# Repeated TensorE matmuls of an audio tower read at the full 128 by 128 shape

### What does this kernel compute?

```python
# front end: frames of 100 samples, hop 160
power = |rfft(frames * window)|**2            # 51 bins
h = (log(power @ mel.T + 1e-6) @ dct.T) @ w_proj + b_proj        # 40 mel bands, 13 coefficients, 192
# attention 0: 64 queries, the other tokens are keys and values
y = layernorm(h); q, k = y[:, :64], y[:, 64:]
o = softmax(q @ k.T / 4) @ k
h = h + concat([transpose(o).reshape(64, 192) @ proj_w.T + proj_b, k])
# experts: 8 dense 192x192, the best 2 of each token are kept
y = layernorm(h); w = top-2 of softmax(y @ router_w.T + router_b)
h = h + sum_k w_k * (y @ expert_w[k].T + expert_b[k])
# attention 1: over all 250 tokens of a clip, normalized over the clip
xn = clip_norm(layernorm(h))
h = h + softmax((xn @ Wq.T) @ (xn @ Wk.T).T) @ (xn @ Wv.T)
# switch: one of 8 experts 192 -> 64 -> 192
y = layernorm(h); p = softmax((y @ enc_w + enc_b) @ sw_w + sw_b)
h = h + max(p) * (gelu(y @ w1[e] + b1[e]) @ w2[e] + b2[e]),  e = argmax(p)
```

### Which lines change?

Matmuls that read a slice of 64, 41 or 40 rows read whole tiles, whose extra rows are zeros in one operand; the mel product and the projection of attention 0 use 128 columns of weights and write 128 rows of PSUM, of which the extra ones are not read. `b2_h` and `hot_t` grow to 96 rows, `mix_b` gets a third slot so that 128 columns can be read, and three small memsets are added at the start. TensorE's wait for the memsets is moved from step 1 to step 0.

```diff
+HOT_ROWS = 96
-        mel_sb = sb("mel_sb", [2 * BINS, MEL])
+        mel_sb = sb("mel_sb", [2 * BINS, 128])
-        b2_h = sb("b2_h", [KB2, C], F16)
+        b2_h = sb("b2_h", [HOT_ROWS, C], F16)
-        mix_b = sb("mix_b", [128, 2, QUERIES])
+        mix_b = sb("mix_b", [128, 3, QUERIES])
-        hot_t = sb("hot_t", [KB2, TOKENS], F16)
+        hot_t = sb("hot_t", [HOT_ROWS, TOKENS], F16)
...
+            pool.memset(mel_sb[:, MEL:128], 0.0)
+            pool.memset(wv_h[0:KB, 3, :], 0.0)
+            pool.memset(qk_h[0:KB, 3, :], 0.0)
...
-                    act.activation(hot_t[:, :], bank_e[0:KB2, 0:TOKENS], ACT.Copy).then_inc(ac_hot_t, 1)
+                    act.activation(hot_t[:, :], bank_e[0:HOT_ROWS, 0:TOKENS], ACT.Copy).then_inc(ac_hot_t, 1)
...
                 if act_g is None:
-                    last_act, kg = act_s[KB:128, 1, toks], slice(KB, 128)
+                    last_act, kg = mixed, slice(0, 128)
...
-                    pe.matmul(bank_a[0:MEL, 0:TOKENS], mel_sb[:, :], power[:, :],
+                    pe.matmul(bank_a[:, 0:TOKENS], mel_sb[:, :], power[:, :],
                               start=True, stop=True).then_inc(pe_mel, 1)
...
-                                (qk_tl[KB:128, 1, half(t)], xn_s[KB:128, 1, :])]
+                                (qk_tl[:, 1, half(t)], xn_s[:, 1, :])]
...
-                        last = pe.matmul(halves(bank_a, T, C)[:, t, :], log_s[0:MEL + 1, half(t)],
-                                         embed_h[0:MEL + 1, 1, :], start=False, stop=True)
+                        last = pe.matmul(halves(bank_a, T, C)[:, t, :], log_s[:, half(t)],
+                                         embed_h[:, 1, :], start=False, stop=True)
...
-                        last = pe.matmul(bank_b[0:QUERIES, 0:C], mix_b[0:rows_, n_, :], attn_sb[0:rows_, n_, :],
+                        last = pe.matmul(bank_b[:, 0:C], mix_b[0:rows_, n_:n_ + 2, :], attn_sb[0:rows_, n_, :],
                                          start=(n_ == 0), stop=(n_ == 1))
...
-                    dve.tensor_scalar(mix_b[0:QUERIES, :, :],
+                    dve.tensor_scalar(mix_b[0:QUERIES, 0:2, :],
```

More of the change, by code:

```diff
@@ L334, in tower @@
         LOADS = {
-            "front": [(ident_sb[:, :], ident), (dft_sb[:, :], dft), (mel_sb[:, :], mel_w),
+            "front": [(ident_sb[:, :], ident), (dft_sb[:, :], dft), (mel_sb[:, 0:MEL], mel_w),
                       (dct_sb[:, :], dct_w), (embed_in[:, :], embed_w)],
@@ L806, in step @@
                     fold_embedding()
+                    pe.wait_ge(s_ones, 1)
                 if first(j, 1):
-                    pe.wait_ge(s_ones, 1)
                     pe.wait_ge(s_folded, 2)
```

### What did one profiled run look like?

How to read it: one execution, slowest core, us unless ns; L and a number is a source line. 1 busy time by engine, 2 the same in 40 slices (tenths; PEclk the granted TensorE clock), 3 DMA queues, 4 the chain that set the end, 5 groups by cost and what they waited for, 6 DMA issues and landing times.

```text
span 949.7 us, 21124 instructions
## 1 busy us (share of the span) xinstructions
PE 882.5 (93%) x6420; PEld 699.9 (74%) x6420; DVE 710.5 (75%) x2743; ACT 615.6 (65%) x1572; POOL 310.4 (33%) x661
## 2 busy tenths in 40 slices
PE   5488999999999999999999999999999999999975
PEld 3266788888787878868787887878788787887763
DVE  1386888888687878868787887878788687889651
ACT  4545577777575767757576775767667575766763
POOL 2113333333233333323333332333333233333330
PEclk9987999999898999989899999999989898999995
DMA  3100000000000000000000000000000000000000
GB/s 107 45 6 6 1 13 7 10 13 14 14 13 14 13 1 13 12 14 13 14 13 1 13 12 14 13 14 13 3 11 12 14 13 14 8 9 10 9 9 17
DMA packets 19362, 13.32 MB, mean 14 GB/s; under 512 B 9224, under 2 KB 18816, under 8 KB 19274
## 3 DMA queue, kind: packets, MB, share of 16 engines
q1 hardware_dynamic: 19274, 12.47, 5.0%
HBM read 6.32 MB, written 6.14 MB: 13 GB/s over the span
## 4 chain that ended last, share of the span: by engine, by line
PE 73%; DVE 11%; issue 8%; DMA 3%; ACT 3%; SPq 1%; DVEq 1%; POOL 0%; POOLq 0%; ACTq 0%
PE bank_x L759 21%; PE bank_c L766 7%; PE bank_d L921 5%; PE bank_d L766 5%; PE bank_d L759 4%; DMA expert_f<-in_expert_w 3%; PE bank_b L989 2%; PE bank_b L910 2%; PE bank_c L759 2%; PE bank_e L759 2%; PE bank_d L997 2%; DVE stats L1054 2%; PE bank_b L868 2%; PE bank_e L850 2%; PE bank_a L943 1%
## 5 line engine op out<-in xcount | busy, mean ns | idle before, releaser
L759 PE MATMUL bank_x<-expert_h,y_s 128*125 128x384 f16 x1024 | 228.0, 348 | 2.3 <-DVE h L1085 2.1
L759 PEld LDWEIGHTS bank_x<-expert_h,y_s 128*125 128x125 f16 x1024 | 141.9, 146 | 31.8 <-DVE h L1085 3.8
L415 POOL TENSOR_SCALAR var_eps<-moments 125x2 f32<-125x2 f32 x128 | 28.7, 224 | 393.9 <-DVE moments L1061 267.5
L1080 DVE SCALAR_TENSOR_TENSOR h<-bank_x,mix_w,h 125x192 f32<-125x192 f32 x256 | 96.6, 409 | 4.0 <-PE bank_x L759 2.3
L419 POOL TENSOR_TENSOR rdev<-var_eps,minus_half 125x2 f32<-125x2 f32 x128 | 92.2, 720 | 10.7
L1085 DVE SCALAR_TENSOR_TENSOR h<-bank_x,mix_w,h 125x192 f32<-125x192 f32 x256 | 93.8, 408 | 0.0
L759 PE MATMUL bank_x<-expert_h,y_g 97*125 97x384 f16 x256 | 88.5, 346 | 0.0
L1054 DVE BATCH_NORM_STATS2 stats<-h 125x6 f32<-125x192 f32 x256 | 79.4, 352 | 8.2 <-ACT h L624 3.9
L766 PE MATMUL bank_c<-y_s,w_h 128*128 128x250 f16 x512 | 74.0, 273 | 5.0 <-ACT units_h L658 3.4
L766 PE MATMUL bank_d<-xn_s,qk_h 128*128 128x250 f16 (+1 forms) x320 | 55.5, 295 | 14.0 <-DVE xn_s L1048 14.0
L624 ACT ACTIVATE h<-bank_a 125x384 f32<-125x384 f32 x32 | 15.7, 491 | 72.8 <-PE bank_a L943 72.8
(11 more groups left out here) (223 smaller groups left out, 2457.1 us busy)
## 6 DMA issues: line engine op xcount, KB each, us to landing
out<-out_sb SPq DMA_DIRECT2D x32, 187.5 KB
frame_sb<-in_x SPq DMA_DIRECT2D x32, 97.7 KB
expert_f<-in_expert_w SPq DMA_DIRECT2D x1, 768.0 KB
expert_f<-in_expert_w SPq DMA_DIRECT2D x1, 582.0 KB
w_sb<-in_w SPq DMA_DIRECT2D x1, 384.0 KB
w_f<-in_w SPq DMA_DIRECT2D x1, 256.0 KB
w_f<-in_w SPq DMA_DIRECT2D x1, 210.0 KB
wv_f<-in_wv SPq DMA_DIRECT2D x1, 192.0 KB, 28.9
```

Source lines behind the costliest of these rows:

```text
L759: last = pe.matmul(out_ap, a_, w_, start=(n == 0), stop=(n == len(five) - 1))
L1080: dve.scalar_tensor_tensor(h2[xp][:, t, :], bank_x[t][0:T, 0:C], mix_w[xp][:, t, 2 * pair:2 * pair + 1], so_far[:, t, :], ALU.mult, ALU.ad ...
```

### What were the times without the change?

| | |
|---|---|
| time, median of 3 runs | 948.31 us (945.21 to 952.06) |
| span of the profiled execution | 949.7 us |
| TensorE matmul busy | 882.5 us (93%), 6420 instructions |
| TensorE weight load busy | 699.9 us (74%) |
| DVE busy | 710.5 us (75%), 2743 instructions |
| ACT busy | 615.6 us (65%) |
| GpSimd busy | 310.4 us (33%) |
| mean granted TensorE clock | 0.942 of full speed |
| chain that ended last | PE 73%, DVE 11%, issue 8%, DMA 3%, ACT 3% |

### Faster or slower?

New time over old: 0.961, so faster.

The changed kernel takes 913.27 us (median of four runs, 911.63 to 913.49) against 947.99 us for the kernel before beside it: ratio 0.961, 95% interval 0.958 to 0.965. So 35 us went, three fifths of the 58 us that were forecast.

A forecast was written before the change was run, and what follows sets the result against it. The prediction took TensorE to bound the steady part. Saving 2.4 us a step, 77 us over 32 clips, less a fifth to a third given back, leaves some 58 us: 948 - 58 = 890 us, range 855 to 932.

The forecast's parts named there:

- the 58 us that were forecast: Whole kernel: the part of the 77 us TensorE saving expected to reach the end, 948 to 890 us.
- Each narrow matmul costs about 0.22 us more than a full one, ten of them a step: TensorE, fp16 query-key product, scores, values, embedding, hot bias: shape switches cost about 2.2 us a step.
- With 0.2 us for the two fp32 products, 2.4 us a step: TensorE's step: fp16 matmuls plus the two fp32 products getting 128 columns save 2.4 us, 77 us over 32 clips.
- A fifth to a third of the gain is given back: Waits between engines, as DVE's load rises from 84% to about 93%, leave some 58 of 77 us.
- The wait that the prediction had in view: TensorE waiting for DVE before the query-key product, 13 times for 14.0 us; a faster TensorE would meet it more often.
- the forecast 77 us: TensorE's predicted saving over 32 clips, at 2.4 us a step, before any is given back.
- The half clock behind each wait could turn it into a loss: Query-key wait in every step, half clock following: 76 us in 19 more steps, about 972 us; slower had chance 0.05.
- the 25 us that this case reckoned with: Extra TensorE waiting in the slower case, which with 76 us of half clock outweighs the 77 us saved.

### Why was the prediction right in direction and too large in size?

**The main cause.** The change does on TensorE what was expected, and more, but DVE is the next limit, and it gets slower when TensorE gets faster: the step can fall by only 1.4 us before it meets DVE's. TensorE's undisturbed step fell from 25.55 to 22.28 us, 105 us over 32 clips; the kernel gained 35 us, from 948 to 913. With the loop written out in both kernels, where DVE no longer stops and the clock stays full, the change still gained only 41.6 us (901.1 to 859.5), with DVE busy 93% of the time and steps of 24.19 us. So some 63 of the 70 missing us are DVE's pace, and the loop's edge accounts for about 7. With GpSimd's subtraction, which runs beside DVE's normalization, cut to a few columns, the changed kernel fell by 28.5 us to 884.8 while the kernel before did not move (ratio 0.9995). The collision of the two instructions is thus a large part of DVE's pace, and the change itself brought it about.

**"Each narrow matmul costs about 0.22 us more than a full one, ten of them a step."** Right, and a little low. Each starts and is followed at the spacing of full ones, 0.11 us, where it was 0.20 and 0.24 us; blocks of ten matmuls with two narrow ones among them (scores, values) each gave 0.51 us or slightly more. By the Trainium skill's page "TensorEngine Tiling (Array Packing)", section "Key Properties", changing the tiling mode drains TensorE. The trace agrees in where the time goes, on both sides of each 64-, 41- or 40-row matmul (0.20 and 0.24 us) and not between full matmuls and those with 97, 104 or 105 rows; that it is a drain no run here shows. Zero rows cost nothing: the matmul that now reads 128 rows takes 0.27 us like its neighbours.

**"With 0.2 us for the two fp32 products, 2.4 us a step."** Too small. TensorE's step fell by 3.27 us. Widening the two fp32 products alone took 12 us off the kernel, about 0.4 us a step, twice the 0.2 taken. Added up place by place along the undisturbed step of the two traces, the fp32 products and their neighbours give 0.50 us (the transposes of the probabilities take 0.44 instead of 0.54 us from start to start) and the ten fp16 matmuls with their successors 2.77 us, 0.28 each instead of 0.22 (the product behind the narrow hot matmul takes 0.43 instead of 0.50 us). This split was read from the traces only.

**"A fifth to a third of the gain is given back."** This is the step that failed: two thirds were, 70 of 105 us. It took DVE's load at 84% and scaled it to 93%, which leaves room that is not there. DVE's busy time is not its pace: with the loop written out, the changed kernel is held by DVE when DVE is busy 93%; of its 33 idle us in 500 the trace puts 4 down to waits, the rest are small gaps between instructions. And one thing was not in the sum: the faster TensorE moves DVE's normalization under GpSimd's subtraction, 415 to 618 ns each, 26 us in all. The wait that the prediction had in view, TensorE's for `xn_s`, did grow from 14 to 43 us: DVE stops for 3.4 to 3.7 us where the loop goes back, once in two steps, and a faster TensorE sees more of that stop. But it is mostly not where the gain went: writing the loop out brought 54 us to the changed kernel and 50 us to the kernel before. That the time still lies well inside the range is partly luck. TensorE's saving was taken too small and the share given back too small, and the two errors work against each other; two thirds given back of the forecast 77 us would have been 922 us, with the measured 105 us it was 913. The Trainium skill, "SBUF — State Buffer", section "Terms", says that DVE and GpSimd share a pair of SBUF ports with an exclusive lock for the whole instruction. The trace agrees that they hold each other up: two DVE instructions of 0.67 us together took 1.32 us beside one subtraction and 2.09 us beside two. That it is a lock on ports no run here shows.

**"The half clock behind each wait could turn it into a loss."** The mechanism was there, its price was not. Between 300 and 800 us the granted clock fell from 0.95 to 0.92 on average, which at 1.2 instead of 2.4 GHz is 80 us at half clock instead of 50. But with 56 matmuls whose results are not read put into the wait, the clock rose to 0.99 and the kernel gained 7.5 us only: at half clock TensorE works through a stretch in which it would otherwise wait for DVE. With them its waits for DVE's `out_sb` grew from 9.3 to 29.8 us. Nor did the wait come in every step; it came once in two, where the loop's edge is. It grew by 29 us, near the 25 us that this case reckoned with.

What was not tried: what DVE stops for at the loop's edge. The instruction queue moves two packets in each stop and DVE goes on about 1.7 us after the second, which speaks for the loading of instructions, but writing the loop out removed the stops and the half clock together, and brought 50 us to the kernel before. Nor was the changed kernel run with its loop written out and the subtraction cut at once, which would show DVE's pace without the collision; 23.1 us a step is an estimate from the traces (24.19 less four times the rise of the normalization from 416 to 679 ns).

### What carries over to other kernels?

Matmuls of 64, 41 or 40 rows among full ones cost 0.22 to 0.28 us each in a stream of fp16 matmuls that start every 0.08 to 0.11 us; reading whole tiles with zeros in the spare rows of one operand takes that away at no price in the steps. Before adding up such a gain, find the next engine's pace per step, not its busy share, and cap the sum at the distance between the two: here the step went from 25.55 to 24.19 us, 1.4 us of TensorE's 3.3. That pace is not fixed, for about 1.1 us of it came only with the change. So look at what the faster engine moves: an instruction of DVE that slides under one of GpSimd can be twice or three times as long, in the trace a group whose mean rises with unchanged code.

### What did the runs show of the hardware?

- The row count that matters here lies between 64 and 96, for fp16: matmuls of 96, 97, 104, 105 and 125 rows keep the spacing of full ones, those of 40, 41 and 64 rows do not. For fp32 products with 64 or 40 columns of weights the loss is smaller, 0.13 us at the projection and 0.08 us at the mel product, and about as much again at their neighbours.
- DVE stops 3.4 to 3.7 us at each of the eleven back edges of a loop whose body has two steps of some 85 DVE instructions, with its operands ready; in straight code it does not. In each stop two packets of the instruction queue start, and DVE goes on about 1.7 us after the second has ended.
- fp32 DVE normalization between tiles of SBUF, 381 ns each when GpSimd does little, took 679 ns on average in the changed kernel with its loop written out, where it lies under GpSimd's subtractions in every step.
